# Relative tables sent by pairs of heads, and gate ranks computed ahead of the experts' weighing

**Profiler page.** The page is one execution under the profiler, slowest core; times in us unless marked ns, Lnnn a source line. Parts: engine busy times, 40 slices in busy tenths (PEclk is TensorE's granted clock), DMA queues, the critical chain, the costliest instruction groups (busy, mean ns, idle before and its releaser), DMA issues.

```text
span 716.4 us, 7417 instructions
## 1 busy us (share of the span) xinstructions
PE 593.2 (83%) x2049; PEld 220.5 (31%) x2072; DVE 471.0 (66%) x809; ACT 402.6 (56%) x705; POOL 255.5 (36%) x213
## 2 busy tenths in 40 slices
PE   7898778848878799699786996898889879997877
PEld 2453223212232343212232532122325332243531
DVE  4258989466987865778798757887967355402233
ACT  2845656573567767724697767246866343442421
POOL 0203556202688650026498600265965100000000
PEclk8886999976998889559999997799966969995788
DMA  6000000000005300000035000000350000025000
GB/s 280 0 1 0 0 1 0 0 0 1 0 0 192 103 2 0 0 1 0 8 108 182 3 0 0 0 0 9 117 176 1 1 0 0 8 88 186 20 0 7
DMA packets 11969, 26.85 MB, mean 37 GB/s; under 512 B 800, under 2 KB 8992, under 8 KB 11552
## 3 DMA queue, kind: packets, MB, share of 16 engines
q1 hardware_dynamic: 11936, 26.48, 11.2%
HBM read 13.40 MB, written 13.07 MB: 37 GB/s over the span
## 4 chain that ended last, share of the span: by engine, by line
PE 52%; DVE 17%; ACT 12%; issue 10%; DMA 6%; POOL 1%; another core or an unknown queue 1%; DVEq 0%; ACTq 0%; SPq 0%; POOLq 0%
PE bank L1099 49%; DMA skew<-es_all 6%; DVE bank L850 4%; PE bank L1418 3%; DVE state L863 2%; ACT qk L434 2%; ACT ps L434 1%; ACT rs L434 1%; ACT es_all L434 1%; ACT hc L434 1%; DVE qk L953 1%; ACT decay L434 1%; DVE es_all L953 1%; ACT yg L434 1%; DVE xpad L808 1%
## 5 line engine op out<-in xcount | busy, mean ns | idle before, releaser
L403 POOL TENSOR_TENSOR hc<-state,c_sb 128x512 f32<-128x512 f32 x128 | 162.3, 1271 | 247.5 <-DVE state L863 245.5
L863 DVE TENSOR_TENSOR_SCAN state<-decay,bank 128x512 f32<-128x512 f32 x110 | 134.3, 1221 | 5.3 <-ACT decay L434 0.9
L434 ACT ACTIVATE c_sb<-bank 128x512 f32<-128x512 f32 x128 | 76.2, 595 | 68.4 <-PE bank L1099 67.5
L1099 PE MATMUL bank<-bc,sel 128*128 128x512 bf16 x233 | 82.8, 430 | 30.5 <-DVE state L863 17.5
L850 DVE TENSOR_TENSOR bank<-bank,du 128x512 f32<-128x512 f32 x128 | 87.8, 686 | 13.3 <-remote 5.7
L434 ACT ACTIVATE decay<-delta,a_neg 128x510 f32<-128x510 f32 x110 | 78.0, 715 | 0.0
L1099 PE MATMUL bank<-hc,packed 128*128 128x512 f32 x132 | 74.8, 651 | 3.7 <-POOL hc L411 2.0
L1099 PE MATMUL bank<-ps,w_f 64*128 64x512 f32 x192 | 67.2, 767 | 0.2
L407 POOL TENSOR_TENSOR hc<-hc 128x512 f32<-128x512 f32 x48 | 61.0, 1270 | 3.8
L1099 PEld LDWEIGHTS bank<-bc,sel 128*128 128x128 bf16 x256 | 21.5, 104 | 118.1 <-DVE state L863 52.4
L953 DVE TENSOR_TENSOR qk<-qk,bank 128x1024 f32<-128x1024 f32 (+1 forms) x32 | 30.5, 952 | 30.1 <-ACT qk L434 17.6
(11 more groups left out here) (206 smaller groups left out, 890.0 us busy)
## 6 DMA issues: line engine op xcount, KB each, us to landing
skew<-es_all SPq DMA_DIRECT2D x16, 766.0 KB, 6.2
ps<-skew SPq DMA_DIRECT2D x16, 512.0 KB, 4.6
qk<-w_dram SPq DMA_DIRECT2D x1, 1536.0 KB, 14.2
packed<-w_dram SPq DMA_DIRECT2D x1, 1488.0 KB, 10.7
packed<-w_dram SPq DMA_DIRECT2D x1, 1245.5 KB, 7.9
out_dram<-fin SPq DMA_DIRECT2D x4, 128.0 KB, 2.3
packed<-w_dram SPq DMA_DIRECT2D x1, 325.5 KB, 3.3
drive<-idx_dram SPq DMA_DIRECT2D x1, 256.0 KB, 2.8
```

What stands on the lines that cost most here:

```text
L403: pool.tensor_tensor(hc[m % RING][:, :], state[m % RING][:, :], c_sb[m % RING][:, :], ALU.mult).then_inc(hc_ready.sem, 1)
L434: return act.activation(out_, in_, fn, **kw)
L863: dve.tensor_tensor_scan(state[m % RING][:, way], decay_of(m, led)[:, way], bank[BB[m % 2]][:, way], 0.0, ALU.mult, ALU.add).then_inc(stat ...
L1099: return pe.matmul(out_, lhsT, rhs, start=start, stop=stop)
```

**Starting point.**

| | before |
|---|---|
| median of three runs | 712.62 us |
| the profiled execution / its span | 718.36 us / 716.4 us |
| mean granted TensorE clock | 0.856 |
| busy: PE / DVE / ACT / POOL | 593.2 / 471.0 / 402.6 / 255.5 us |
| chain that ended last: PE / DVE / ACT / issue / DMA | 52 / 17 / 12 / 10 / 6% |
| DMA of the tables: store x16, 766.0 KB each, to landing | 6.2 us |
| DMA of the tables: shifted load x16, 512.0 KB each, to landing | 4.6 us |
| ranks of the first experts, five VectorE operations, second round | 0.40 + 1.49 + 0.42 + 0.42 + 0.42 us |
| the `is_equal` among them, and the same one of the second experts, third round | 1.49 us and 0.42 us |

**Computes.**

```python
# L0 experts (the L1 experts add the two chosen ones without weights, and with H = 128)
logits = xt @ Wr + br
probs = softmax(logits)
top_p, top_idx = top_k(probs, 2)
weights = top_p / top_p.sum(axis=-1, keepdims=True)
h = gelu(einsum('end,edh->enh', xe, W1) + b1[:, None, :])
y = einsum('enh,ehd->end', h, W2) + b2[:, None, :]
out = (weights[:, :, None] * take(y, top_idx)).sum(axis=1)
...
# L1 attention; enc[clip(s - t, -30, 30) + 30] is the encoding of a distance
rel = enc[clip(arange(t)[None, :] - arange(t)[:, None], -30, 30) + 30]
pos = (rel @ Wpos.T + bpos).reshape(t, t, h, hd)
qk_score = einsum('bhtd,bhsd->bhts', q + u_bias, k)
pos_score = einsum('bhtd,tshd->bhts', q + v_bias, pos)
attn = softmax((qk_score + pos_score) / sqrt(hd))
ctx = einsum('bhts,bhsd->bhtd', attn, v)
```

**Modification.** The tables go out and in by pairs of heads: eight stores and eight loads a group in place of four and four, each of half the size. SyncE issues the store of a pair before it waits for the store of the pair before and issues that pair's load. ScalarE waits, for every pair from the fifth on, for the store of the pair four before; VectorE waits for the load of each pair. Secondly, in rounds two to four VectorE computes the ranks and gates of the first experts before the first weighing of the second experts, where they stood behind the first and second slot's work. Thirdly, in those rounds TensorE gets eleven products of constants (128x128 by 128x256) at the head of the experts' stage: three before the transposes of the second experts' gates, two behind them, and six behind the first spread gate. They go to PSUM bank 2, and nobody reads them.

```diff
--- before.py
+++ after.py
@@ -336,8 +336,8 @@
         ptc_ready = signal("ptc_ready", list(range(GSEQ * NH)))
         ctx_ready = signal("ctx_ready", list(range(GSEQ)))
 
-        skew_out = [signal(f"skew_out{b}", list(range(16))) for b in range(TILES)]
-        skew_in = [signal(f"skew_in{b}", list(range(16))) for b in range(TILES)]
+        skew_out = [signal(f"skew_out{e}", list(range(16))) for e in range(NPAIR)]
+        skew_in = [signal(f"skew_in{e}", list(range(16))) for e in range(NPAIR)]
         stored = signal("stored", list(range(16)))
 
         block = ctx.enter_context(nc.Block())
@@ -350,14 +350,23 @@
 
             def skews(i):
 
-                for b in range(TILES):
-                    sp.wait_ge(*es_ready(i, NH * (b + 1)))
-                    sp.dma_start(skew[b], es[b % 2][:, :, :]).then_inc(skew_out[b].sem, 16)
-                    sp.wait_ge(*skew_out[b](i, 16))
+                def shift_in(e):
+
+                    b, pair = pair_of(e)
+                    sp.wait_ge(*skew_out[e](i, 16))
                     rows = skew[b]
-                    shifted = bass.AP(rows.tensor, rows.offset + P - 1,
-                                      [[NH * SKEW - 1, P], [SKEW, NH], [1, S]])
-                    sp.dma_start(ps[:, b, :, :], shifted).then_inc(skew_in[b].sem, 16)
+                    shifted = bass.AP(rows.tensor, rows.offset + pair[0] * SKEW + P - 1,
+                                      [[NH * SKEW - 1, P], [SKEW, 2], [1, S]])
+                    sp.dma_start(ps[:, b, pair[0]:pair[0] + 2, :], shifted).then_inc(skew_in[e].sem, 16)
+
+                for e in range(NPAIR):
+                    b, pair = pair_of(e)
+                    mine = slice(pair[0], pair[0] + 2)
+                    sp.wait_ge(*es_ready(i, 2 * (e + 1)))
+                    sp.dma_start(skew[b][:, mine, :], es[b % 2][:, mine, :]).then_inc(skew_out[e].sem, 16)
+                    if e:
+                        shift_in(e - 1)
+                shift_in(NPAIR - 1)
 
             def store(i):
                 sp.wait_ge(*mv[1](i, "h"))
@@ -592,8 +601,8 @@
                     e = E_AT.index(k)
                     b, pair = pair_of(e)
                     act.wait_ge(*e_ready(i, e + 1))
-                    if e % 2 == 0 and b >= 2:
-                        act.wait_ge(*skew_out[b - 2](i, 16))
+                    if e >= NH:
+                        act.wait_ge(*skew_out[e - NH](i, 16))
                     for a, h in enumerate(pair):
                         afn(es[b % 2][:, h, :], rel_bank(e, a)[:, 0:SKEW], ACT.Copy).then_inc(es_ready.sem, 1)
                 for s, at_ in enumerate(T_AT):
@@ -977,8 +986,7 @@
                 e = k - S_AT
                 if 0 <= e < NPAIR:
                     b, pair = pair_of(e)
-                    if e % 2 == 0:
-                        dve.wait_ge(*skew_in[b](i, 16))
+                    dve.wait_ge(*skew_in[e](i, 16))
                     dve.wait_ge(*s_ready(i, e + 1))
                     for a, h in enumerate(pair):
                         j = b * NH + h
@@ -1054,7 +1062,7 @@
                     take_gates(before, 1)
                 if after is not None:
                     finish(after, 1)
-                if i is not None and before is None:
+                if i is not None:
                     ranks(i, 0)
                     gates(i, 0)
                 if after is not None:
@@ -1070,10 +1078,6 @@
                         weigh(i, 0, slice(q, q + 1))
                     for n in lead_of(s, len(slots), after):
                         scan(after, n, True)
-                    if m == 1 and i is not None and q == 0:
-                        ranks(i, 0)
-                    if m == 1 and i is not None and q == 1:
-                        gates(i, 0)
                     if m == 1 and q == NE // 2 - 1:
                         add_half(before, 1)
                 if i is not None:
@@ -1314,12 +1318,19 @@
                     pe.wait_ge(*mv[0](i, "x"))
                 m, q = slots[0]
                 up((i, before)[m], m, q)
+                busy = i is not None and before is not None
+                if busy:
+                    awake(3, 2)
                 if before is not None:
                     pe.wait_ge(*mv[1](before, "logits"))
                 if i is not None:
                     pe.wait_ge(*mv[0](i, "logits"))
                 turn_gates((i, before)[m], m)
+                if busy:
+                    awake(2, 2)
                 spread((i, before)[m], m, 0)
+                if busy:
+                    awake(6, 2)
                 for s, (m, q) in enumerate(slots):
                     g = (i, before)[m]
                     if i is None:
```

**Forecast.** The path was taken to run through TensorE, its clock and a few waits. Tables 15, order 3 and products 4 us made 22 off 712.6, so 690.6; discounted by 2 us, the forecast was 693 us, range 681 to 709.

**After the run.** The kernel now needs 3.7% less time.

The changed kernel takes 692.21 us, the median of four executions (682.83 to 698.94), where the kernel before takes 711.96 us in the same comparison (709.39 to 723.04). The ratio is 0.9628, with a 95% interval of 0.9548 to 0.9707; it rests on the changed kernel's two fastest executions (682.83 and 686.41 us), where the two medians alone would give 0.972, and the profiled execution took 698.02 us, so its trace shows less than this gain.

What follows compares the result with a forecast made beforehand.

Steps and rivals of the forecast that it cites:

- The waits for a store would vanish: Relative tables: ScalarE's waits for a store, 1.59 us in round three and 4.00 us in round five, should both vanish.
- Tables 15 us: Relative tables, rounds two to five: removing waits and some half-clock stretch saves 1.5, 1.5, 3 and 9 us.
- Order alone, 3 us: Experts, rounds two to four: ranks and gates ahead delay the first weighing less, saving 1 us a stage.
- Constant products, 2, 2 and 0 us: Experts' three stages: products fill TensorE's wait and may bring the clock back three slots early, 4 us in all.
- The price of 3 us a slot: Experts' slots: up to 3 us saved per slot at returned clock, from slots of 7.85 and 4.79 us.
- Two microseconds off for more transfers: Table transfers: eight move the same bytes through the same queue at more fixed time, so the gain is discounted 2 us.
- The way to the other side, 720 us: Experts and tables: clock stays half, ranks add 4 us to three stages, tables give nothing; about 720 us; slower given 0.05.

**Why the prediction was right, and where its terms were off.**

The forecast was 693 us, and 692.21 us was measured (ratio 0.9628, interval 0.9548 to 0.9707). **The main cause of the gain is that the buffers of the relative tables are free earlier, so that ScalarE and behind it TensorE no longer wait 1.6 to 4 us for a store in the attention, and TensorE's clock spends less time at half (1.2 for 2.4 GHz) there.** Three measurements carry this. The four attention parts, cut between fixed VectorE operations in rounds two to five, took 17.7 us less of the 20.5 us by which the end of the work moved between the two traces. The kernel before with only its stores cut into pairs of heads, and its loads left whole, took 691.60 us (ratio 0.9666), with 24.6 us less in these parts: the whole measured gain without the rest of the change. And the kernel before with constant products put into TensorE's hole, the wait left in place, took 11.6 us less in these parts (708.78 us in all, ratio 0.9813): that much came back though the buffer was free no earlier, with the clock. With loads by pairs as well, the attention parts took 26.5 us less (702.99 us in all, ratio 0.9849). So it is the store, which frees the buffer, and hardly the earlier load, that matters.

Point by point:

- *The waits for a store would vanish.* Right for rounds two to four, where 1.94, 1.59 and 2.01 us went. In round five 1.09 and 4.00 us became 1.10 us.
- *Tables 15 us: 1.5, 1.5, 3 and 9 in rounds two to five.* The sum was near the measured 17.7, but its terms were not: 8.9, 0.9, 6.1 and 1.8 us. That the sum fits is luck. What failed is how the clock was placed: 5 us of it were credited to the fifth round, and next to none to the second. In round two the granted clock had fallen to 0.67 and 0.64 behind the hole as well, and again to 0.72 and 0.50 some 15 us later, and stayed at 1.00 after the change. With constant products in the hole and the wait left in place, round two's attention part took 67.5 us for 72.9, so about 5.4 of its 8.9 us are clock; the other 3.5 us were not separated. In round five the clock fell to half after the change too, at 630 us, and its mean over that part was 0.79 before and after; with the tables changed alone it was 0.87 and the part took 51.6 us, where the changed kernel took 56.4.
- *Order alone, 3 us* (the ranks and gates computed ahead of the first weighing). Not found. With the tables changed, ranks ahead without the constant products left the three experts' parts (from the Mamba layer's output to the half sum of the second experts, rounds two to four) at 111.4 us together, beside 111.7 without. The pieces were foreseen rightly: `is_equal` took 0.42 us ahead and 1.49 us between the weighings, and the second gate's spreading product, which waits for the first weighing, came about 4.2 us later, counted from the Mamba output. What is saved between the weighings is paid in front.
- *Constant products, 2, 2 and 0 us.* With the order's 3 us, the experts were to give 7 us; their three parts gave 0.4, 4.3 and -2.7 us, 2.0 together. The products did bring the clock to 1.00 by 285 us in round two, but then TensorE was idle for 2.62 us behind the ranks, and the first two slots (of two experts each) took 7.25 and 6.96 us, where they had taken 8.98 and 7.85 us: the 2.6 us saved did not pay for the later start. In another execution, of the kernel with the experts' change alone, the clock held longer there and round two's part took 37.0 us for 40.9. In round three, with an equal idle time of 2.63 us, the clock held, and the slots took 4.48 and 4.24 us for 8.99 and 7.14. In round four the part took 2.7 us more; why was not found. The price of 3 us a slot was read from unlike slots, the second of round two (7.85 us) and the third of round three (4.79 us); the second of round three took 7.14 us.
- *Two microseconds off for more transfers.* Not needed. A store took 4.2 us from issue to landing where one of twice the size took 6.2, and a load 3.8 for 4.6, and they overlap. From the two stores, an estimate of the part that does not shrink with size is 4.2 - (6.2 - 4.2) = 2.2 us; it takes the two medians as if nothing else ran on the queue. The Trainium skill, in "DMA: Bandwidth & Descriptors", advises transfers of 1 MiB or more (section "Bandwidth"), and puts the fixed cost of one at about 2.0 us for those issued by GpSimd (section "Anatomy of one DMA — SWDGE (gpsimd) path"). The fixed cost is near the estimate, though these stores are issued by SyncE; the advice does not decide here, since smaller stores gave the buffer back sooner and the kernel was faster.
- *The way to the other side, 720 us* (products that leave the clock at half, ranks that add 4 us a stage, tables that give nothing). The clock at half behind the ranks came in round two and not in round three, and the tables gave far more than nothing.

The Trainium skill, "TensorE: Matmul & The Clock Gate", section "What's actually happening", says that "the default state is throttled, and activity releases the throttle". The traces agree: a hole in TensorE's work, filled with products that nobody reads, left the granted clock at 1.00 where it had been 0.67 and 0.64.

How much of the whole is the experts' change stays open. With the tables alone the kernel took 702.99 us (ratio 0.9849), with ranks ahead as well 700.20 (0.9792), with products instead 696.02 (0.9711), and with both 692.21 (0.9628): the order fits a share of some 10 us, but the kernel with stores by pairs and whole loads reached 691.60 us without any of it. The traces do not show such a share either. From the tables alone to the changed kernel, the last experts (behind round five's attention), which no part of the change touches, took 8.8 us less (38.9 and 30.1 us), the three experts' parts 4.6 us less, and the attention parts 8.8 us more. Why the clock returned in the last experts of one and not of the other was not found. With the tables alone, and with either of the experts' two changes added, the attention parts took 236 to 237 us, and in the changed kernel 246 us; its trace is of an execution of 698.02 us, so its faster executions may have gained more than 17.7 us there, which is not shown.

**What to carry to other kernels.**

When a small buffer goes out to memory and is then filled again, look at who waits for the store, and cut the store so that the first pieces leave while the last are being made: here half the size took 17.7 us off the attention parts (24.6 us with the stores cut alone), though the waits for a store came to 10.6 us in all. Price a hole in TensorE's work with the half-clock stretch behind it, in every round that has one; filling it with constant products shows how much of it is clock. Let constant products last until the real work comes: where they ran out 2.6 us before it, the clock fell again in one of two rounds.

**What the runs showed of the hardware that was not expected.**

The time of one and the same kernel follows its mean granted clock. In one comparison the kernel before took 708.83 us at 0.876 and 720.64 us at 0.849; the changed kernel took 682.83 us at 0.926 and 698.94 us at 0.897. Beside that, the tables alone took 703.05 us at 0.871 where the kernel before took 708.89 us at 0.870, so at an equal clock some 6 us are left for what is not clock (one execution of each).

The same hole does not always cost the clock. Behind 1.59 us of waiting in round three the kernel before kept 1.00 for the next 10 us and more; with the experts' part changed alone, the same stretch, behind a wait of 1.71 us, fell to 0.60 and the attention part took 70.5 us for 64.8. The last experts, which no change touched, took 28.6 to 38.9 us over the eight kernels. So a change can go along with 6 to 9 us won or lost in a part that it does not touch.

An `is_equal` of VectorE took 1.49 us between the weighings, where a GpSimd multiplication ran beside it, and 0.42 us ahead of them, where GpSimd was idle. In the same stretch two small operations on the gates took 0.85 and 1.30 us beside GpSimd's multiplications, and 0.19 and 0.18 us ahead of the weighings. Nothing was run that separates GpSimd from the place in the program, so GpSimd as the cause is only argued.
